# An eigensolver kernel whose small matmuls stream more columns: 63 instead of 3, 128 instead of some 40

### Which function is being tuned?

```python
# layer 0: 8 Euler steps on h of shape (16, 512, 128)
ax = einsum('nm,bmd->bnd', adj_mx, h)
f  = alph * 0.5 * (ax - h) + h @ w_eff - h + x0
h  = h + dt * f
# layer 1: the spectrum of a normalised Laplacian of a 512 x 512 matrix
deg    = sum(A, axis=0) + sum(A, axis=1) - diagonal(A)
L_norm = d_inv_sqrt[:, None] * (diag(deg) - A) * d_inv_sqrt[None, :]
_, U   = eigh(L_norm)
out    = relu(einsum('mn,bnd->bmd', U.T, features) @ W1 + b1) @ W2 + b2
result = einsum('nm,bmd->bnd', U, out)
```

### What does the change do?

Two operands become wider. A product's moving operand, 3 columns, is repeated 21 times by a stride of zero, so 63 columns are streamed. Their results go to PSUM columns that nobody reads, but for the first 3. The last of the matmuls that accumulate into one tile keeps 3 columns. The results of the four tiles now lie 64 PSUM columns apart, and ACT's copy reads with that stride. The dots stream 128 columns for every tile but the last one, which keeps its width.

The table of Euler units and streams changes as well:

- in the four-tile stage one unit, at place 2, instead of two (places 1 and 2), and no stream instead of one
- in the three-tile stage one unit in panel columns and two in the others, instead of two everywhere
- in the two-tile stage two units a column, as before. By the sum of the table the 551 units end at k = 374 instead of k = 283; from there to k = 382 there are four streams a column, as there were before from k = 284
- for k = 0 to 7 two streams at each place instead of three

By stage the units are 238, 256 and 57 before and 119, 192 and 240 after; the streams are 167, 0 and 398 before and 32, 0 and 32 after. The one-tile stage and everything behind the column loop keep their instructions.

```diff
+PIECES = 128
+REPEATS = 21
+DOT_WIDTH = 128
...
-            wanted = (0, 1, 1) if n_on > 1 else (0, 0, 0)
-            extra = (0, 0, 1) if n_on > 3 else (0, 0, 0)
+            wanted = (0, 0, 0) if n_on == 1 else (0, 0, 1) if n_on == 4 or n_on == 3 and panel else (0, 1, 1)
+            extra = (0, 0, 0)
             if k < 8:
-                wanted, extra = (0, 0, 0), (0, 3, 3)
+                wanted, extra = (0, 0, 0), (0, 2, 2)
...
-                            last = nc.tensor.matmul(ps[3][:, 16 + 3 * m:19 + 3 * m], parts[current[k]][:, q, j, m * P:(m + 1) * P],
-                                                    xsp16[:, j, :, 1], start=(j == tp and q == 0),
+                            repeats = 1 if j == T - 1 and q == PARTS - 1 else REPEATS
+                            last = nc.tensor.matmul(ps[3][:, PIECES + 64 * m:PIECES + 64 * m + 3 * repeats].rearrange("p (r c) -> p r c", c=3),
+                                                    parts[current[k]][:, q, j, m * P:(m + 1) * P],
+                                                    xsp16[:, j:j + 1, :, 1].broadcast_to([P, repeats, 3]), start=(j == tp and q == 0),
...
-                    last = nc.tensor.matmul(ps[2][:, 0:2 * npend + 3], over(x_of(j)), flat[:, j, 2 * first:2 * k + 3],
+                    width = DOT_WIDTH if j < T - 1 else 2 * npend + 3
+                    last = nc.tensor.matmul(ps[2][:, 0:width], over(x_of(j)), flat[:, j, 2 * first:2 * first + width],
...
-                                             ps[3][:, 16 + 3 * tp:16 + 3 * T].rearrange("p (t q) -> p t q", q=3),
+                                             ps[3][:, PIECES + 64 * tp:PIECES + 64 * T].rearrange("p (t q) -> p t q", q=64)[:, :, 0:3],
```

### What does the profiler show before the change?

The page is one execution under the profiler, slowest core; times in us unless marked ns, Lnnn a source line. Parts: engine busy times, 40 slices in busy tenths (PEclk is TensorE's granted clock), DMA queues, the critical chain, the costliest instruction groups (busy, mean ns, idle before and its releaser), DMA issues.

```text
span 4297.5 us, 79434 instructions
## 1 busy us (share of the span) xinstructions
PE 3166.0 (74%) x22031; PEld 2432.4 (57%) x22031; DVE 2679.4 (62%) x15199; ACT 1115.6 (26%) x5033; POOL 1420.3 (33%) x6517
## 2 busy tenths in 40 slices
PE   8999999999999999998888987777213323221078
PEld 7778777767776876776777776666203222110034
DVE  4444444444554454455655557777888999989934
ACT  2322322232333333333333334443100000000012
POOL 4464434334444444455655553333100000000000
PEclk7665767665665565566876765555555656565589
DMA  2000000000000000000000000000000000000001
GB/s 56 2 2 2 2 2 2 2 2 2 2 2 1 2 2 1 1 2 6 2 1 2 2 1 1 1 1 1 28 0 1 0 0 0 0 0 0 0 0 40
DMA packets 14652, 18.51 MB, mean 4 GB/s; under 512 B 1664, under 2 KB 11008, under 8 KB 13952
## 3 DMA queue, kind: packets, MB, share of 16 engines
q1 hardware_dynamic: 14208, 13.42, 1.0%
HBM read 9.22 MB, written 4.19 MB: 3 GB/s over the span
## 4 chain that ended last, share of the span: by engine, by line
PE 56%; DVE 33%; issue 4%; ACT 3%; POOL 3%; DVEq 0%; DMA 0%; POOLq 0%; ACTq 0%
PE ps L765 10%; PE ps L726 9%; PE ps L699 5%; PE ps L677 5%; PE ps L691 5%; DVE h L2254 4%; PE ps L745 4%; PE ps L752 3%; PE ps L835 3%; PE ps L823 2%; DVE ps L1680 2%; DVE small L1669 1%; PE ps L1037 1%; ACT small L1379 1%; PE ps L821 1%
## 5 line engine op out<-in xcount | busy, mean ns | idle before, releaser
L765 PEld LDWEIGHTS ps<-UR 128*128 128x128 f32 x2552 | 516.8, 274 | 217.1 <-DVE UR L1825 93.2
L1674 DVE RECIPROCAL small<-small 128x1 f32<-128x1 f32 x511 | 83.7, 164 | 839.0 <-ACT small L1379 835.1
L765 PE MATMUL ps<-UR 128*128 128x41 f32 (+19 forms) x2552 | 487.1, 333 | 93.2 <-ACT UR L1419 70.7
L726 PE MATMUL ps<-ident 128*128 128x256 f32 x1130 | 455.2, 534 | 0.0
L1152 POOL TENSOR_SCALAR small<-small 128x1 f32<-128x1 f32 x511 | 118.2, 231 | 866.6 <-ACT small L1381 862.5
L752 PEld LDWEIGHTS ps<-cw,big 128*128 128x128 bf16 x11088 | 367.9, 104 | 6.8 <-issue 4.0
L745 PE MATMUL ps<-UR,ident 128*128 128x18 f32 (+2 forms) x1020 | 275.7, 357 | 120.5 <-DVE UR L1682 112.0
L752 PE MATMUL ps<-cw,big 128*128 128x3 bf16 x11088 | 342.1, 165 | 6.6 <-ACT cw L1366 3.9
L726 PEld LDWEIGHTS ps<-ident 128*128 128x128 f32 x1130 | 275.7, 268 | 87.0 <-issue 60.6
L835 PEld LDWEIGHTS ps<-small 128*128 128x128 f32 x766 | 183.0, 278 | 238.9 <-issue 220.4
L1753 DVE SCALAR_TENSOR_TENSOR small<-small,ps 128x1 f32<-128x1 f32 x383 | 84.3, 220 | 362.0 <-PE ps L835 356.9
(11 more groups left out here) (623 smaller groups left out, 7801.1 us busy)
## 6 DMA issues: line engine op xcount, KB each, us to landing
out<-xs SPq DMA_DIRECT2D x16, 256.0 KB, 2.3
m<-in_adj SPq DMA_DIRECT2D x1, 1024.0 KB, 5.5
before<-c_before SPq DMA_DIRECT2D x1, 1024.0 KB, 5.2
notafter<-c_notafter SPq DMA_DIRECT2D x1, 1024.0 KB, 7.3
sib<-c_sib SPq DMA_DIRECT2D x1, 448.0 KB, 3.4
own<-c_own SPq DMA_DIRECT2D x1, 384.0 KB, 3.2
big<-c_iota SPq DMA_DIRECT2D x1, 256.0 KB, 3.5
h<-c_lanes SPq DMA_DIRECT2D x1, 186.0 KB, 3.3
```

Source lines behind the costliest of these rows:

```text
L726: nc.tensor.matmul(ps[6 if place == 1 else 2][:, 2 * P:4 * P].rearrange("p (a d) -> p a d", a=2), ident[:, 0:P], ident[:, 0:P].unsqueeze(1 ...
L765: last = nc.tensor.matmul(ps[2][:, 0:2 * npend + 3], over(x_of(j)), flat[:, j, 2 * first:2 * k + 3], start=(j == tp), stop=(j == T - 1))
```

### How long did it take before?

| | |
|---|---|
| median of three runs | 4299.89 us |
| the profiled execution | 4299.29 us |
| its span, first to last instruction | 4297.5 us |
| PE busy | 3166.0 us, 74% |
| DVE busy | 2679.4 us, 62% |
| POOL busy | 1420.3 us, 33% |
| ACT busy | 1115.6 us, 26% |
| mean granted clock of PE | 0.636 |
| products, line 752 | 11088 matmuls, 342.1 us |
| dots, line 765 | 2552 instructions, 487.1 us |
| streams, line 726 | 1130 instructions, 455.2 us |

### What was predicted before the run?

PE, mostly at its low clock, was taken to bound the column loop. Column times weighted by high-clock share gave 708, 630, 587 and 45 us, together 1970 against 2527, hence 3,740 us, range 3,620 to 3,970.

### What happened to the run time?

Change in run time: -11.0%.

The changed kernel takes 3831.95 us, the median of four runs (3822.48 to 3841.28), against 4305.78 us for the kernel before in the same session. The ratio is 0.890, 95% interval 0.887 to 0.894. Forecast were 3,740 us and a range of 3,620 to 3,970. The profiled execution's span is 3820.7 us, 476.8 us less than before; 557 were forecast.

The account below looks back on a forecast made before the run.

Parts of the forecast that it names:

- What bounds the kernel: Column loop: bound by PE over most of its length, with PE mostly at its low clock level.
- The product's price: Products widened to 63 columns: 48 take 1.36 us at the high clock, 2.42 us at the low.
- The upper bound that I had set aside: Products: 27 ns more for each if weights and columns did not overlap, 1.2 us even at the high clock.
- Dots: Dots at 128 columns: 0.08 us more a column, since each instruction already takes as long as its weight load.
- Units and streams: Four-tile stage: place 1 unit was hidden when high; removed stream saves 0.43 us high, 0.85 low; moved units cost nothing.
- The share that is high: Wide stages: share at the high clock becomes 0.82, 0.88 and 0.90 in the four-, three- and two-tile stages.
- a clock of 0.9 and more in the four-tile stage: Sign in the profile after: granted clock there rises from 0.66 to at least 0.9, one-tile stage stays 0.50.
- the forecast's mixture of the two: Four-tile stage, high clock: 56 plain columns at 5.0 us and 63 panel columns at 5.7, mean 5.37 us.
- the narrow units: Narrow Euler units among the first 70, in some 20 four-tile columns, speak against a high clock share.
- Rival B: Wide stages: the clock does not follow width, shares stay 0.32, 0.18, 0.46; 4,303 us, no change; chance 0.06.
- Rival C: Wide stages: clock stays low, wide products cost 1.2 us more per four-tile column; all low 4,640 us; chance 0.06.

Follow-up runs that it names:

- The kernel of its own: Separate TensorE-only kernel, groups of 96 bf16 matmuls, computes nothing of the reference; at the high clock 63 columns start every 29 ns in one run, 40 ns in repeats.
- the placed table: Changed kernel with two units per wide column, one where panel matmuls precede cy, no stream until units end: 3730.95 us with repeats, 3699.53 us with one contiguous operand.
- the one-run operand: Changed kernel with each product's 63 columns read in one run from a zero-padded buffer instead of 21 repeats of 3: 3793.44 us, ratio 0.883.

### Why was the prediction right, and where it was off?

*What bounds the kernel: right.* The clock was the gain. Stages with clocks that rose got shorter, the one with 0.50 kept its 468 us. The operands alone, at the old table, bring the clock to 0.98 and 0.99.

*The product's price: wrong at the high clock, right at the low.* I took 1.36 us for 48 products at the high clock, at most 29 ns each; they take 1.86. (44 matmuls of at most 29.3 ns come to 0.19 us over 25 ns each, and not to the 0.16 that I gave as the most.) The bound was read from matmuls whose operand lay in one run, and I carried it to an operand of 21 repeats without asking for its pattern. The kernel of its own shows 29 ns for the one and 40 for the other. The upper bound that I had set aside, weights and columns one after the other, was not the cause either. In the kernel the difference is best read at the placed table, 31 us, all in the four-tile stage. At the changed table it is 39 us between two sessions (3831.95 against 3793.44), and the intervals of the ratios overlap; there the one-run operand made the four-tile stage 30 us shorter and the three-tile stage 12, and the two-tile stage 22 us longer, at a clock of 0.86 instead of 0.90. Why the last happened is open.

By the Trainium skill's page "TensorE: Matmul & The Clock Gate", section "Back-to-back issue gap", 1 to 64 columns cost the same. The runs agree up to 45 columns (25 ns) and not at 63, which take 29 ns in one run and 40 ns in repeats.

*Dots: right.* Eight instructions take 0.85 us at the high clock, the reflected dot's two 0.22.

*Units and streams: right in what they cost, wrong in what I made of it.* I wrote that the unit between pivot row and cy is hidden when the clock is high, and yet counted its removal as no loss. It brings nothing: with the unit and the stream back the four-tile stage is 6 us shorter at a clock of 0.98. Its columns at the high clock are dearer, 5.76 us plain and 6.76 in panels where the changed kernel has 5.51 and 6.04, and the clock more than pays for it. Unit and stream came back together there, so this does not say which of them does it.

*The share that is high: too high in all three stages, most of all in the four-tile stage.* The clocks of 0.82, 0.89 and 0.90 are 0.64, 0.78 and 0.80 of the time. My sum used the share as one of the columns, and since a low column is longer, these are not the same: averaged over columns it is 0.68, 0.83 and 0.84, against forecasts of 0.82, 0.88 and 0.90. I had named a clock of 0.9 and more in the four-tile stage as a sign of being right, and it did not come: it is 0.82, and the stage took 767.7 us instead of 708.

*The 60 us of that stage, and some luck.* Cut from cy to cy, the columns that lay wholly at the high clock took 5.51 us plain (20 of them) and 6.04 in panels (41), 5.79 in the forecast's mixture of the two, where I had 5.37; what is left of the stage's mean of 6.45 makes the low share 7.85 us a column, where I had 8.6. So in 119 columns the share missed by some +54 us and the high columns, mostly the products, by +34, and the low columns, priced too dear, gave back 29. Without that offset the stage would have missed by nearly 90 us. The three-tile stage missed by 5, the two-tile stage by 10 and the first 8 columns by 5 us.

I had put the narrow units at some 20 columns; of the first 71 units, which the four-tile stage runs one a column, 37 hold no matmul of 512 columns. Two windows of the changed kernel go with that, k = 64 to 79, nearly all with narrow units, and k = 48 to 63, 12 of them with 512-wide ones:

```profile
438.50:550.50 112.00, 102.46 (x1127) 93.85 (x1131) 57.61 (x342) 33.87 (x160) 47.81 (x221) 0.67 0.01 2
338.40:438.50 100.10, 88.94 (x1070) 73.69 (x1073) 57.44 (x344) 34.77 (x158) 51.37 (x233) 0.88 0.01 2
```

The clock is 0.67 in one and 0.88 in the other. No run changed the kind of unit alone.

*Rival B, that width is not what the clock follows: refuted* by the width alone at the old table (3774 us) and by the table alone (4319 us). The rule of the Trainium skill that goes with it (page "TensorE: Matmul & The Clock Gate", section "Why this matters for your kernels": keep TensorE busy) does not hold here by itself: 51 us of uninterrupted work with 32 rows left the clock at 0.50.

*Rival C, a low clock with wide operands: real, but only in one stage of a kernel that lacks the wide dots,* 919.7 against 888.3 us.

### What carries over to other kernels?

Where a chain of small matmuls runs at the low clock, ask what each one streams, not only how busy PE is. Columns that cost little at the high clock can buy it, but half of such a measure may bring little more than a third of its gain, as either operand alone did here. Before PE work that lies beside a wait of the chain is taken out, try what it does for the clock. A padded operand should be read in one run and not in short repeats, and its price is to be measured at both clocks. A share of time is not a share of columns when the two kinds of column differ in length.

### What did the runs show of the hardware that I had not expected?

- The access pattern has a price at the high clock: 63 bf16 columns as 21 repeats of 3 start every 40 ns, as one run every 29 ns. In the kernel 48 products take 1.86 and 1.49 us.
- 45 columns cost no more than 3 at the high clock, 25 ns, with new weights each time.
- Matmuls of 512 columns that use 32 rows, back to back for 51 us, left the clock at 0.50; with 128 rows it rose to 0.99.
- The parts do not add up: 0.043 and 0.041 of the time alone, 0.118 together.
- In the two-tile stage of the changed kernel the clock fell behind every one of the eight columns whose two units are transposes, before the next cy.
